# A two-layer transformer kernel on one core: gates by transfers, an earlier modulation step, and the order inside a step

## The chip, the cores and the metric

The kernel runs on one core of a Trainium2 chip. The metric is the device time of one execution in microseconds (us); lower is better. The program is one launch; all inputs lie in HBM.

## What is computed

Two transformer blocks, one after the other, over x of 16 sequences x 64 positions x 128 features in float32, with 16 heads of 8 features. Cut to what matters:

```
# block 0 (layer norm, eps 1e-5, gamma and beta from cond @ ln_w.T + ln_b)
x = x + attn(rope(q), rope(k), v of adaln1(x)) @ sa_out.T
x = x + attn(rope(q of adaln2(x)), rope(k), v of context) @ ca_out.T
x = x + gelu_exact(adaln3(x) @ w1.T + b1) @ w2.T + b2
# block 1 (layer norm, eps 1e-6)
shift_a, scale_a, gate_a, shift_m, scale_m, gate_m = split(silu(cond) @ W_mod + b_mod, 6)
x = x + gate_a * (attn(self, of ln(x) * (1 + scale_a) + shift_a) @ W_proj + b_proj)
x = x + attn(q of ln(x), k and v of ln(context)) @ W_cproj + b_cproj
x = x + gate_m * (gelu_tanh((ln(x) * (1 + scale_m) + shift_m) @ W_mlp1 + b_mlp1) @ W_mlp2 + b_mlp2)
```

## The kernel before, in words

The work is cut into 48 items: six kinds of sub-block (SELF0, CROSS0, FFN0, SELF1, CROSS1, FFN1) by eight pairs of sequences. An item g is kind g // 8 and pair g % 8; a pair fills 128 partitions (2 x 64 positions). Everything stays in SBUF: x, the context, all weights (w), and the tables.

The order is a software pipeline written out by hand. Each engine has its own loop over the same steps t = -2 .. 53 (`for t in steps()`), and in a step it does a fixed list of parts, each for an item that lies a fixed distance behind t. Engines run their lists in order and wait for one another by semaphores only. For item g: VectorE takes the statistics (`statistics`, L681 to L687) at step g - 2, GpSimd the inverse deviation rstd (`invert_deviation`, L408) and VectorE z (`normalise`, L699) at g - 1 (ScalarE makes z in `scale_and_shift`, L508, for items 2 to 15); TensorE transposes z into T_ps (`turn_input`, L873) at g and ScalarE writes xnT with scale and shift (`modulate`, L498, or L487 in CROSS1). At g + 1 TensorE projects (`project`), and VectorE turns q and k by the rope tables (`rope`, `rope_sum`, L712 and L723, SELF0 and CROSS0) or ScalarE copies them with a bias (L517). At g + 2 GpSimd spreads q over eight masked copies QM, two multiplies of 128x512 (`spread_q`, L399), and TensorE makes the scores in ST_ps. At g + 3 VectorE takes column maxima mk (`column_maxima`, L731) and joins them into mx by two small instructions (`join_maxima`, L741), and SyncE lays mx out as `flat` by a transfer (L363). At g + 4 TensorE subtracts the maxima (`take_maxima`, L955), ScalarE takes the exponentials P (L555) and TensorE weighs the values into O_ps (`weigh_values`). At g + 5 VectorE inverts the sums and divides (rden, o, L754 and L763), TensorE transposes o (`turn_output`, L983), ScalarE copies it to oT (`copy_output`, L565). At g + 6 TensorE makes the block's output (`block_output`) and VectorE adds it to x (`add_residual`, L780), in SELF1 and FFN1 after a multiply by the gate, gy (`gate_output`, L770).
The line of every TensorE matmul that goes by the helper `matmul` is L821.

A feed-forward item has its first product at g + 2, the gelu there or a step later, and its second product at g + 5. GpSimd also adds the output bias to x (`add_bias`, L430) and, in gated kinds, first multiplies it by the gate (L426). The tile O_ps is shared: `weigh_values` of item g waits until `copy_output` of item g - 1 has read it (`wait(pe, o_ready, a)`).

The order inside VectorE's step is: modulation or gate parts, column_maxima, rden and o, gate_output, join_maxima, add_residual, normalise(t + 1), rope(t - 1), statistics(t + 2). Inside ScalarE's step: exponentials(t - 4), modulate(t), copy_output(t - 5), then the copies of q, k and v, z, gelus. Inside GpSimd's: spread_q(t - 2), invert_deviation(t + 1), clear_context_values (a memset of 128x2304 and four small ones, at t = -1), add_bias(t - 2).

Modulation of block 1 at DIT_STEP = 21: at step 20 VectorE makes silu(cond); at the end of step 21 TensorE makes shifts and scales (8 instructions) and the two gate rows, each a matmul with wmod and one of a row of ones with the bias row; the results lie in the third bank of ST_ps, free while feed-forward items pass. At step 22 VectorE reads the shifts and scales and writes the gates as a rounded part and a remainder (`set_rows`). At steps 22 to 25 TensorE spreads them, two pairs a step, by matmuls with the 0/1 matrix `pairs` (`gates`), which ScalarE has rounded at step 21 (`round_pairs`, L472), and at steps 23 to 26 VectorE copies 128x512 into gate_rep (L639).

Start: SyncE queues x of pair 0, modulation weights of block 0, the first part of w (six blocks), x of the other pairs, the second part of w, ctxT and so on; ScalarE queues condT, vec, const, few, sel, row and the biases spread over partitions. Before its first step TensorE does three matmuls of 128x512 on a constant (`raise_clock`, each seen as two instructions), and two more after the modulation matmuls at t = -1; the transpose of item 0 is at t = 0.

Of the kernel before, what the change touches and what calls it, by code (L numbers as in the profile page):

```python
# [23 lines left out]
ALU = mybir.AluOpType  # L24
# [18 lines left out]
DIT_STEP = 21  # L43
# [21 lines left out]
W_PARTS = [(0, W_COLS["o0"][1]), (W_COLS["q1"][0], W_COLS["o1"][1]), (W_COLS["w1_2"][0], W_COLS["w2_2"][1]),  # L65
# [78 lines left out]
def build(nc, x_d, ctx_d, ctxT_d, condT_d, w_d, lnw_d, wmod_d, vec_d, row_d, const_d, few_d, out_d):  # L144
    with ExitStack() as stack:
# [17 lines left out]
        row = sb("row", [1, R_N])  # L163
        const = sb("const", [128, C_N])
        few = sb("few", [16, F_N])
# [8 lines left out]
        gate = sb("gate", [B, 2, 2 * D], F32R)  # L174
        pairs = sb("pairs", [B, PAIRS * 2 * S], F32R)
# [40 lines left out]
        loaded = {n: sem(f"loaded_{n}") for n in ("x0", "x", "ctx", "ctxT", "const", "few", "vec", "lnw0", "lnw", "mod", "row", "sel", "bias")}  # L216
# [18 lines left out]
        pairs_ready = sem("pairs_ready")  # L235
        gate_ps_done = sem("gate_ps_done")
        gate_ready = sem("gate_ready")
# [105 lines left out]
        def _(sp):  # L343
            x_v = x_d.rearrange("(p t) d -> t p d", p=PAIRS)
# [10 lines left out]
            sp.dma_start(wmod[:], wmod_d).then_inc(loaded["mod"], 16)  # L355
            sp.dma_start(ctx[:], ctx_d.rearrange("(p t) d -> t p d", p=PAIRS)).then_inc(loaded["ctx"], 16)
            for a in range(len(ATTN_ITEMS)):

                sp.wait_ge(mx_ready, 2 * a + 2)
                wait(sp, st_done, a - 1)  # L360
                if a == 0:
                    sp.wait_ge(flat_cleared, 1)
                sp.dma_start(flat[0:4, a % 2].bitcast(F32).rearrange("p (j q) -> p j q", q=32),  # L363
                             mx[:, a % 2].bitcast(F32)).then_inc(flat_ready[a % 2], 16)
# [8 lines left out]
        def _(pool):  # L373
# [41 lines left out]
            def add_bias(g):  # L415
# [6 lines left out]
                if kind(g) in (SELF1, FFN1):  # L422
                    m = gated_before(g)
                    pool.wait_ge(gate_ready, 2)
# [17 lines left out]
            for t in steps():  # L442
# [4 lines left out]
                if t == -1:  # L447
                    clear_context_values()
# [4 lines left out]
        def _(act):  # L453
            act.dma_start(condT[:], condT_d).then_inc(loaded["vec"], 16)
            act.dma_start(vec[:], vec_d).then_inc(loaded["vec"], 16)
            act.dma_start(const[:], const_d).then_inc(loaded["const"], 16)
            act.dma_start(few[:], few_d).then_inc(loaded["few"], 16)
            act.wait_ge(sel_cleared, 1)
            act.dma_start(sel[0:4].rearrange("p b c -> p (b c)"), few_d[0:4, F_SEL:F_SEL + 256]).then_inc(loaded["sel"], 16)
            act.dma_start(row[:], row_d).then_inc(loaded["row"], 16)  # L460
            act.dma_start(bias_rep[:].rearrange("p n d -> p (n d)"),
                          row_d[0:1, R_FB2:R_FB2 + 4 * D].broadcast_to([128, 4 * D])).then_inc(loaded["bias"], 16)
# [7 lines left out]

            def round_pairs():
                nc.scalar.activation(pairs[:], few[:, F_PAIR:F_PAIR + PAIRS * 2 * S], ACT.Identity).then_inc(pairs_ready, 1)  # L472
# [108 lines left out]
            for t in steps():  # L581
                if attn(t - 4):
                    exponentials(t - 4)
                if valid(t):
                    modulate(t)
                if attn(t - 5):
                    copy_output(t - 5)
# [10 lines left out]
                if t == DIT_STEP:  # L598
                    round_pairs()
# [6 lines left out]
        def _(dve):  # L606
# [10 lines left out]
            def set_modulation_dit():  # L617

                dve.wait_ge(mod_ps_done, 3)
                dve.wait_ge(rows_ps_done, 1)  # L620
# [8 lines left out]
            def set_rows():  # L629

                dve.wait_ge(rows_ps_done, 1)
                nc.vector.tensor_copy(gate[:, 0], ST_ps[:, 1024:1536][0:16, 256:512]).then_inc(rows_ready, 1)
                dve.wait_ge(rows_ready, 1)
                nc.vector.tensor_tensor(gate[:, 1], ST_ps[:, 1024:1536][0:16, 256:512], gate[:, 0].bitcast(F32),
                                        ALU.subtract).then_inc(rows_ready, 1)

            def spread_gates(n):
                dve.wait_ge(gate_ps_done, n + 1)
                nc.vector.tensor_copy(gate_rep[:, 2 * n:2 * n + 2].rearrange("p n a d -> p (n a d)"),  # L639
                                      ST_ps[:, 1024:1536]).then_inc(gate_ready, 1)  # L640
# [144 lines left out]
            for t in steps():  # L785
# [27 lines left out]
                if valid(t + 2):  # L813
                    statistics(t + 2)
                if t in (1, 2):
                    rope_context(t - 1)

        @block.tensor
        def _(pe):
# [14 lines left out]
            def modulation_dit():  # L834

                wait(pe, p_ready, attention_index(FFN0 * PAIRS))
                pe.wait_ge(loaded["mod"], 16)
                pe.wait_ge(silu_done, 1)
# [4 lines left out]
            def rows():  # L843

                ones = few[0:1, F_ONES:F_ONES + 128]
                pe.wait_ge(loaded["row"], 16)
                for n, (part, r) in enumerate(((2, R_GA), (5, R_GM))):
# [288 lines left out]
```

## Time and profile before

| | |
|---|---|
| median of three runs | 205.76 us (205.12 to 206.4) |
| profiled execution: its time | 204.38 us |
| its span (first to last instruction) | 202.6 us |
| TensorE matmuls busy | 185.9 us, 92% of the span |
| VectorE busy | 153.7 us, 76% |
| ScalarE busy | 127.6 us, 63% |
| GpSimd busy | 124.2 us, 61% |

Times in rows are us from the span's start. A timeline row is: start, us, engine, line, operation, out<-in, count; in square brackets the idle time of that engine before it and what ended it. PE is TensorE, PEld its weight loads, DVE VectorE, ACT ScalarE, POOL GpSimd, SP SyncE. A busy share is an average over stages with different limits, so a stage is read by itself.

### The profile page before, as it was taken

The numbers are of one execution on the slowest core, as the hardware profiler recorded it, in microseconds if no ns is written. First come the engines' busy times: TensorE is split into PE (matmuls) and PEld (weight loads), VectorE is DVE, ScalarE is ACT, GpSimd is POOL, SyncE is SP. The second block draws the span as 40 slices with busy tenths as digits, with TensorE's granted clock in tenths as the row PEclk, the third lists the DMA queues.
The fourth block names the chain that finished last, engine by engine and source line by source line (L and its number), as shares of the span: only waits on it lengthen the run. The fifth ranks groups of instructions, "written<-read, shape, count | busy, mean of one in ns | idle before, by whom it ended". The sixth has DMA issues, their size and how long they took to land.

```text
span 202.6 us, 6026 instructions
## 1 busy us (share of the span) xinstructions
PE 185.9 (92%) x2038; PEld 135.8 (67%) x2038; DVE 153.7 (76%) x494; ACT 127.6 (63%) x373; POOL 124.2 (61%) x197
## 2 busy tenths in 40 slices
PE   7799699999999998989999899999999999886994
PEld 3386467665765765769789476665776767675994
DVE  6477987889998999663565887999999988953533
ACT  2256576666466445388568877777656777469861
POOL 6467375556776775313045987888888866725520
PEclk9999999999999999996999999999999999999999
DMA  5995000000000000000000000000000000000001
GB/s 146 338 400 151 5 5 2 5 5 5 5 2 8 2 5 2 5 5 3 0 0 0 5 2 6 3 6 3 5 2 6 2 8 2 5 2 5 27 27 55
DMA packets 7512, 6.41 MB, mean 32 GB/s; under 512 B 2853, under 2 KB 6185, under 8 KB 7482
## 3 DMA queue, kind: packets, MB, share of 16 engines
q1 hardware_dynamic: 6864, 5.51, 9.0%
q10 hardware_dynamic: 618, 0.52, 0.8%
q8 instruction: 17, 0.28, 0.6%
q14 instruction: 13, 0.11, 0.2%
HBM read 5.23 MB, written 0.52 MB: 28 GB/s over the span
## 4 chain that ended last, share of the span: by engine, by line
PE 58%; DVE 17%; issue 9%; ACT 8%; DMA 5%; SPq 1%; DVEq 0%; ACTq 0%
PE ST_ps L821 17%; PE O_ps L821 14%; PE QK_ps L821 10%; PE ST_ps L955 7%; PE VY_ps L821 5%; DVE mk L731 3%; ACT P L555 3%; DMA x<-in_x 3%; DMA flat<-mx 2%; PE O_ps L983 2%; PE T_ps L873 2%; DVE turned L712 2%; ACT xnT L498 2%; DVE stats L681 2%; DVE o L763 1%
## 5 line engine op out<-in xcount | busy, mean ns | idle before, releaser
L399 POOL TENSOR_TENSOR QM<-qkT,const 128x512 f32<-128x512 f32 x64 | 65.5, 1044 | 34.3 <-DVE qkT L723 13.9
L555 ACT ACTIVATE P<-ST_ps 128x1024 f32<-128x1024 f32 x32 | 32.8, 1025 | 47.4 <-PE ST_ps L955 47.4
L408 POOL TENSOR_TENSOR rstd<-var,minus_half 128x1 f32<-128x1 f32 x56 | 30.9, 558 | 31.5 <-DVE var L687 31.5
L731 DVE TRANSPOSE_TENSOR_REDUCE mk<-ST_ps 128x32 f32<-128x1024 f32 x32 | 40.0, 1250 | 3.0 <-PE ST_ps L821 3.0
L821 PEld LDWEIGHTS O_ps<-VM,P 128*64 128x64 f32 x768 | 24.4, 138 | 19.4 <-issue 19.4
L821 PE MATMUL QK_ps<-xnT,w 128*128 128x128 f32 x224 | 33.7, 286 | 0.7 <-ACT hT L577 0.7
L498 ACT ACTIVATE xnT<-T_ps,mod_shift,mod_scale 128x64 f32<-128x64 f32 x80 | 28.2, 412 | 5.3 <-DVE mod_shift L614 3.8
L821 PEld LDWEIGHTS QK_ps<-xnT,w 128*128 128x128 f32 x224 | 28.9, 196 | 1.8 <-issue 1.0
L821 PE MATMUL O_ps<-VM,P 128*64 128x18 f32 x768 | 26.7, 212 | 1.2 <-ACT oT L565 1.2
L821 PE MATMUL ST_ps<-QM,qkT 64*64 64x512 f32 x192 | 26.3, 615 | 0.7 <-ACT P L555 0.7
L955 PE MATMUL ST_ps<-flat,negsel 128*128 128x512 f32 x64 | 23.5, 448 | 3.3 <-DMA flat<-mx 3.3
L699 DVE TENSOR_SCALAR z<-x,mv,rstd 128x128 f32<-128x128 f32 x34 | 14.6, 428 | 2.5 <-POOL rstd L408 2.2
L873 PE MATMUL T_ps<-const,z 128*128 128x128 f32 x56 | 14.6, 284 | 1.9 <-ACT xnT L498 1.9
L681 DVE BATCH_NORM_STATS2 stats<-x 128x6 f32<-128x128 f32 x48 | 13.7, 285 | 2.1 <-DMA x<-in_x 2.1
L741 DVE TENSOR_TENSOR mx<-mk 32x32 fp32r<-32x32 f32 x64 | 13.1, 205 | 2.0
L533 ACT ACTIVATE VM<-QK_ps 64x64 f32<-64x64 f32 x64 | 14.3, 223 | 0.6
L955 PEld LDWEIGHTS ST_ps<-flat,negsel 128*128 128x128 f32 x64 | 9.5, 188 | 5.2 <-DMA flat<-mx 4.4
L983 PE MATMUL O_ps<-const,o 128*128 128x128 f32 x32 | 10.2, 318 | 2.8 <-DVE o L763 2.5
L821 PE MATMUL VY_ps<-w,oT 128*128 128x128 f32 x64 | 12.7, 280 | 0.0
L780 DVE TENSOR_TENSOR x<-x,VY_ps 128x128 f32<-128x128 f32 x28 | 8.0, 287 | 5.9 <-PE VY_ps L821 5.3
L873 PEld LDWEIGHTS T_ps<-const,z 128*128 128x128 f32 x56 | 7.9, 141 | 6.8 <-DVE z L699 2.7
L821 PEld LDWEIGHTS O_ps<-ctx_VM,P 128*64 128x64 f32 x256 | 8.2, 138 | 6.3 <-issue 6.3
(91 smaller groups left out, 312.0 us busy)
## 6 DMA issues: line engine op xcount, KB each, us to landing
w<-in_w SPq DMA_DIRECT2D x2, 512.0 KB, 9.3
w<-in_w SPq DMA_DIRECT2D x2, 384.0 KB, 5.3
ctxT<-in_ctxT SPq DMA_DIRECT2D x1, 512.0 KB, 7.9
w<-in_w SPq DMA_DIRECT2D x2, 256.0 KB, 8.8
ctx<-in_ctx SPq DMA_DIRECT2D x1, 512.0 KB, 11.5
flat<-mx SPq DMA_DIRECT2D x32, 8.0 KB
out_x<-x SPq DMA_DIRECT2D x8, 64.0 KB, 1.6
x<-in_x SPq DMA_DIRECT2D x1, 448.0 KB, 6.1
```

Source lines behind the costliest of these rows:

```text
L399: nc.gpsimd.tensor_tensor(QM[:, a % 3, b], q, hp_mask, ALU.mult).then_inc(qm_ready, 1)
L408: nc.gpsimd.tensor_tensor(rstd[:, g % 2, i:i + 1], var[:, g % 2, i:i + 1], minus_half[:], ALU.pow).then_inc(rstd_done, 1)
L498: i = nc.scalar.activation(xnT[:, g % 3, 0, b], T_ps[:, S * b:S * b + S], ACT.Identity, scale=mod_scale[:, k, 2 * p + b:2 * p + b + 1], bi ...
L533: i = nc.scalar.activation(VM[at:at + 64, m % 4, b, :, VC * h2:VC * h2 + HD], value_tile(g)[64 * b:64 * b + 64, 64 * h2:64 * h2 + 64].rear ...
L555: nc.scalar.activation(P[:, a % 2].rearrange("p b h s -> p (b h s)"), ST_ps[:, 1024 * (a % 2):1024 * (a % 2) + 1024], ACT.Exp, scale=SCALE ...
L681: nc.vector.bn_stats(stats[:, g % 2, i], src[:, p]).then_inc(stats_done, 1)
L699: nc.vector.tensor_scalar(z[:, g % 2, i], src[:, p], mv[:, g % 2, i, 0:1], rstd[:, g % 2, i:i + 1], ALU.subtract, ALU.mult).then_inc(z_rea ...
L731: nc.vector.tensor_reduce(mk[:, a % 2], ST_ps[:, 1024 * (a % 2):1024 * (a % 2) + 1024].rearrange("p (j q) -> p q j", q=32), AX.X, ALU.max, ...
L821: return nc.tensor.matmul(out, lhsT, rhs, start=first, stop=last)
L873: mm = nc.tensor.transpose(T_ps[:, 128 * i:128 * i + 128], z[:, g % 2, i], ident)
L955: i = nc.tensor.matmul(ST_ps[:, at:at + 512], negsel[:, b], flat[:, a % 2], start=False, stop=True, skip_group_check=True)
L983: nc.tensor.transpose(O_ps[:, 384:512], o[:, a % 2], ident).then_inc(o_turned, 1)
```

## The change

Five edits. (1) The gates: TensorE makes the two rows without the bias, VectorE adds the bias (`gate_bias`, 16x256, loaded once), and SyncE spreads them with sixteen transfers of 64 partitions x 1 KB each from SBUF to SBUF, queued between the `flat` transfers of attention items 15 and 16. The matrix `pairs`, its rounding, the gate matmuls and the four copies go. (2) DIT_STEP is 20; silu at step 19; the row and modulation matmuls stand between `project` and `first_product` on TensorE, their readers at the end of VectorE's step 20. (3) ScalarE's `copy_output` stands ahead of `modulate`. (4) VectorE's `statistics(t + 2)` stands right behind `add_residual`, ahead of `normalise` and `rope`. (5) The start: other parts of w, `const` first on ScalarE's queue, the spread biases to SyncE's queue behind wmod, `few` and `row` not loaded, transpose of item 0 at t = -1 ahead of the modulation matmuls, three warm-up matmuls instead of five (two and one), GpSimd's memset of ctx_VM at t = 0.

```diff
-DIT_STEP = 21
+DIT_STEP = 20
...
-W_PARTS = [(0, W_COLS["o0"][1]), (W_COLS["q1"][0], W_COLS["o1"][1]), (W_COLS["w1_2"][0], W_COLS["w2_2"][1]),
+W_PARTS = [(0, W_COLS["v0"][1]), (W_COLS["o0"][0], W_COLS["o1"][1]), (W_COLS["w1_2"][0], W_COLS["w2_2"][1]),
...
+            def spread_gates():
+
+                sp.wait_ge(rows_ready, 1)
+                for q in range(PAIRS):
+                    for b in range(2):
+                        n = 2 * q + b
+                        sp.dma_start(gate_rep[64 * b:64 * b + 64, q].rearrange("p n d -> p (n d)"),
+                                     gate[n:n + 1].unsqueeze(1).broadcast_to([1, S, 2 * D])).then_inc(gate_loaded[q], 16)
...
+            sp.dma_start(bias_rep[:].rearrange("p n d -> p (n d)"),
+                         row_d[0:1, R_FB2:R_FB2 + 4 * D].broadcast_to([128, 4 * D])).then_inc(loaded["bias"], 16)
...
+                if a == 2 * PAIRS:
+                    spread_gates()
...
-                    pool.wait_ge(gate_ready, 2)
+                    pool.wait_ge(gate_loaded[p], 32)
...
-                if t == -1:
+                if t == 0:
                     clear_context_values()
...
+            act.dma_start(const[:], const_d).then_inc(loaded["const"], 16)
             act.dma_start(condT[:], condT_d).then_inc(loaded["vec"], 16)
             act.dma_start(vec[:], vec_d).then_inc(loaded["vec"], 16)
-            act.dma_start(const[:], const_d).then_inc(loaded["const"], 16)
-            act.dma_start(few[:], few_d).then_inc(loaded["few"], 16)
...
-            act.dma_start(row[:], row_d).then_inc(loaded["row"], 16)
...
+            act.dma_start(gate_bias[:], row_d[0:1, R_GA:R_GA + 2 * D].broadcast_to([B, 2 * D])).then_inc(loaded["gate_bias"], 16)
...
+                if attn(t - 5):
+                    copy_output(t - 5)
                 if valid(t):
                     modulate(t)
-                if attn(t - 5):
-                    copy_output(t - 5)
...
-                if t == DIT_STEP:
-                    round_pairs()
...
+                nc.vector.tensor_tensor(gate[:], ST_ps[:, 1024:1536][0:16, 256:512], gate_bias[:], ALU.add).then_inc(rows_ready, 1)
...
+                dve.wait_ge(gate_loaded[g % PAIRS], 32)
...
-                if t == DIT_STEP + 1:
-                    set_modulation_dit()
-                    set_rows()
-                if t in range(DIT_STEP + 2, DIT_STEP + 6):
-                    spread_gates(t - DIT_STEP - 2)
...
+                if valid(t + 2):
+                    statistics(t + 2)
                 if valid(t + 1) and not scaled(t + 1):
                     normalise(t + 1)
...
-                if valid(t + 2):
-                    statistics(t + 2)
...
+                if t == DIT_STEP:
+                    set_gates()
+                    set_modulation_dit()
...
+                for n, part in enumerate((2, 5)):
+                    i = matmul(ST_ps[:, 1024:1536][0:16, 256 + 128 * n:384 + 128 * n], siluT[:], wmod[:, 128 * part:128 * part + 128])
...
-            raise_clock(3)
+            raise_clock(2)
...
-                if valid(t):
-                    if t == 0:
-                        pe.wait_ge(loaded["const"], 16)
+                if t == -1:
+                    pe.wait_ge(loaded["const"], 16)
+                    turn_input(0)
+                if valid(t) and t > 0:
                     turn_input(t)
...
+                if t == DIT_STEP:
+                    rows()
+                    modulation_dit()
...
-                    raise_clock(2)
+                    raise_clock(1)
```

## Rows read from the trace of the kernel before

**Rows 1.** Windows: length, busy (instructions) by engine, granted clock, DMA share, GB/s.

```profile
29.54:48.44 18.90, 18.05 (x225) 12.89 (x225) 15.39 (x44) 12.17 (x37) 11.28 (x17) 1.00 0.02 4
48.44:79.52 31.08, 30.67 (x400) 20.42 (x400) 28.46 (x90) 16.21 (x39) 22.00 (x31) 1.00 0.02 4
90.00:95.00 5.00, 4.47 (x24) 4.12 (x23) 2.41 (x11) 4.55 (x18) 0.97 (x2) 0.66 0.01 3
130.64:161.32 30.68, 29.72 (x374) 20.66 (x372) 29.09 (x106) 21.09 (x65) 26.27 (x39) 1.00 0.02 4
```

**Rows 2.** Timeline of the first 10 us.

```profile
1.44 5.05 PE L821 MATMUL ST_ps<-warm 128*128 128x512 f32 x6 [1.44 <-DVE warm L782]
...
4.00 2.03 POOL L434 MEMSET ctx_VM<- 128x2304 f32 x1
4.09 2.01 DVE L699 TENSOR_SCALAR z<-x,mv,rstd 128x128 f32<-128x128 f32 x1 [0.74 <-POOL rstd L408]
...
8.20 0.29 DVE L681 BATCH_NORM_STATS2 stats<-x 128x6 f32<-128x128 f32 x1 [2.09 <-DMA x<-in_x]
...
9.31 0.70 ACT L498 ACTIVATE xnT<-T_ps,mod_shift,mod_scale 128x64 f32<-128x64 f32 x2 [3.82 <-DVE mod_shift L614]
```

**Rows 3.** Timeline, one step of SELF0, VectorE's rope and GpSimd's QM.

```profile
40.26 0.69 DVE L712 TENSOR_TENSOR turned<-QK_ps,const 128x512 f32<-128x512 f32 x1 [0.57 <-PE QK_ps L821]
...
41.55 2.05 POOL L399 TENSOR_TENSOR QM<-qkT,const 128x512 f32<-128x512 f32 x2 [1.81 <-PE ST_ps L821]
```

**Rows 4.** Timeline, one step of CROSS0, VectorE and GpSimd's QM.

```profile
57.02 0.42 DVE L712 TENSOR_TENSOR turned<-QK_ps,const 128x256 f32<-128x256 f32 x1
...
57.69 0.29 DVE L681 BATCH_NORM_STATS2 stats<-x 128x6 f32<-128x128 f32 x1
57.92 2.05 POOL L399 TENSOR_TENSOR QM<-qkT,const 128x512 f32<-128x512 f32 x2 [0.96 <-DVE qkT L723]
...
58.30 1.25 DVE L731 TRANSPOSE_TENSOR_REDUCE mk<-ST_ps 128x32 f32<-128x1024 f32 x1
...
60.05 0.40 DVE L741 TENSOR_TENSOR mx<-mk 32x32 fp32r<-32x32 f32 x2
```

**Rows 5.** Timeline at the start of SELF1: QM and the two mx instructions.

```profile
115.96 2.04 POOL L399 TENSOR_TENSOR QM<-qkT,const 128x512 f32<-128x512 f32 x2
...
117.37 0.89 DVE L741 TENSOR_TENSOR mx<-mk 32x32 fp32r<-32x32 f32 x2
```

**Rows 6.** The page's groups: busy, mean ns, idle before, releaser.

```profile
L780 DVE TENSOR_TENSOR x<-x,VY_ps 128x128 f32<-128x128 f32 x28 | 8.0, 287 | 5.9 <-PE VY_ps L821 5.3
```

**Rows 7.** Timeline, one step of CROSS1, VectorE and GpSimd's QM.

```profile
153.37 0.53 DVE L780 TENSOR_TENSOR x<-x,gy 128x128 f32<-128x128 f32 x1
...
154.08 0.34 DVE L699 TENSOR_SCALAR z<-ctx,mv,rstd 128x128 f32<-128x128 f32 x1
154.34 0.28 DVE L681 BATCH_NORM_STATS2 stats<-x 128x6 f32<-128x128 f32 x1
...
154.67 2.05 POOL L399 TENSOR_TENSOR QM<-qkT,const 128x512 f32<-128x512 f32 x2 [0.91 <-ACT qkT L517]
...
155.14 1.25 DVE L731 TRANSPOSE_TENSOR_REDUCE mk<-ST_ps 128x32 f32<-128x1024 f32 x1
```

**Rows 8.** Timeline of TensorE from the end of CROSS0 through FFN0.

```profile
88.92 1.11 PE L821 MATMUL O_ps<-ctx_VM,P 128*64 128x18 f32 x32 [0.63 <-ACT oT L565]
...
93.22 0.42 PE L873 MATMUL T_ps<-const,z 128*128 128x128 f32 x1
...
96.04 0.96 PE L821 MATMUL ST_ps<-siluT,wmod 128*128 128x16 f32 x8
...
98.21 0.33 PE L873 MATMUL T_ps<-const,z 128*128 128x128 f32 x1
...
102.96 0.73 PE L821 MATMUL ST_ps<-gate,pairs 16*128 16x256 f32 x4
```

**Rows 9.** The page's DMA issues: count, size of each, median us to landing.

```profile
out_x<-x SPq DMA_DIRECT2D x8, 64.0 KB, 1.6
```

More of the change, by code:

```diff
@@ L162, in build @@
         vec = sb("vec", [D, V_N])
-        row = sb("row", [1, R_N])
         const = sb("const", [128, C_N])
-        few = sb("few", [16, F_N])
+        gate_bias = sb("gate_bias", [B, 2 * D])
         condT = sb("condT", [D, B])
@@ L173, in build @@
         siluT = sb("siluT", [D, B])
-        gate = sb("gate", [B, 2, 2 * D], F32R)
-        pairs = sb("pairs", [B, PAIRS * 2 * S], F32R)
+        gate = sb("gate", [B, 2 * D])
         gate_rep = sb("gate_rep", [128, PAIRS, 2, D])
@@ L214, in build @@
         ident = const[:, C_ID:C_ID + 128]
-        loaded = {n: sem(f"loaded_{n}") for n in ("x0", "x", "ctx", "ctxT", "const", "few", "vec", "lnw0", "lnw", "mod", "row", "sel", "bias")}
+        loaded = {n: sem(f"loaded_{n}") for n in ("x0", "x", "ctx", "ctxT", "const", "vec", "lnw0", "lnw", "mod", "sel", "bias", "gate_bias")}
         w_loaded = [sem(f"w_loaded_{n}") for n in range(len(W_PARTS))]
@@ L234, in build @@
         rows_ready = sem("rows_ready")
-        pairs_ready = sem("pairs_ready")
-        gate_ps_done = sem("gate_ps_done")
-        gate_ready = sem("gate_ready")
+        gate_loaded = [sem(f"gate_loaded_{n}") for n in range(PAIRS)]
         sel_ready = sem("sel_ready")
@@ L469, in round_selectors @@
                 nc.scalar.activation(negsel[:], sel[:], ACT.Identity).then_inc(sel_ready, 1)
-            def round_pairs():
-                nc.scalar.activation(pairs[:], few[:, F_PAIR:F_PAIR + PAIRS * 2 * S], ACT.Identity).then_inc(pairs_ready, 1)
             def modulate(g):
@@ L619, in set_modulation_dit @@
                 dve.wait_ge(mod_ps_done, 3)
-                dve.wait_ge(rows_ps_done, 1)
                 for k, part in ((3, 0), (4, 3)):
@@ L627, in set_modulation_dit, with set_gates @@
                                             1.0, ALU.add, ALU.add).then_inc(mod_ready, 1)
-            def set_rows():
+            def set_gates():
                 dve.wait_ge(rows_ps_done, 1)
[L632 to L640, printed above, removed]
+                dve.wait_ge(mod_ps_done, 3)
+                dve.wait_ge(loaded["gate_bias"], 16)
+                nc.vector.tensor_tensor(gate[:], ST_ps[:, 1024:1536][0:16, 256:512], gate_bias[:], ALU.add).then_inc(rows_ready, 1)
             def silu():
@@ L834, in modulation_dit @@
             def modulation_dit():
-                wait(pe, p_ready, attention_index(FFN0 * PAIRS))
-                pe.wait_ge(loaded["mod"], 16)
-                pe.wait_ge(silu_done, 1)
                 for n, part in enumerate((0, 1, 3, 4)):
@@ L843, in rows @@
             def rows():
-                ones = few[0:1, F_ONES:F_ONES + 128]
-                pe.wait_ge(loaded["row"], 16)
-                for n, (part, r) in enumerate(((2, R_GA), (5, R_GM))):
-                    matmul(ST_ps[:, 1024:1536][0:16, 256 + 128 * n:384 + 128 * n], siluT[:], wmod[:, 128 * part:128 * part + 128], last=False)
-                    i = matmul(ST_ps[:, 1024:1536][0:16, 256 + 128 * n:384 + 128 * n], ones[:, 0:16], row[:, r:r + 128], first=False)
-                i.then_inc(rows_ps_done, 1)
-            def gates(n):
-                pe.wait_ge(rows_ready, 2)
-                pe.wait_ge(pairs_ready, 1)
-                pe.wait_ge(mod_ready, 10)
-                wait(pe, gate_ready, n)
-                for j in range(2):
-                    p = 2 * n + j
-                    for part in range(2):
-                        i = matmul(ST_ps[:, 1024:1536][:, 256 * j:256 * j + 256], pairs[:, 128 * p:128 * p + 128], gate[:, part],
-                                   part == 0, part == 1)
-                i.then_inc(gate_ps_done, 1)
+                wait(pe, p_ready, attention_index(FFN0 * PAIRS))
+                pe.wait_ge(loaded["mod"], 16)
+                pe.wait_ge(silu_done, 1)
+                for n, part in enumerate((2, 5)):
+                    i = matmul(ST_ps[:, 1024:1536][0:16, 256 + 128 * n:384 + 128 * n], siluT[:], wmod[:, 128 * part:128 * part + 128])
+                i.then_inc(rows_ps_done, 1)
             def turn_input(g):
@@ L931, in scores @@
                 if g == SELF1 * PAIRS + 1:
-                    pe.wait_ge(gate_ready, 4)
+                    pe.wait_ge(rows_ready, 1)
+                    pe.wait_ge(mod_ready, 10)
                 if kind(g) == CROSS0:
@@ L1060, in _ @@
                     weigh_values(t - 4)
-                if t == DIT_STEP:
-                    modulation_dit()
-                    rows()
-                if t in range(DIT_STEP + 1, DIT_STEP + 5):
-                    gates(t - DIT_STEP - 1)
 def _packed_weights(i):
```

2 lines of the change are left out of this document (removed).

## The prediction

> **What bounds the kernel now.** I read the windows of each stage first, then the timeline inside one step of each stage, engine by engine, then what ended the idle time. A step moves every engine on by one pair. In the first self-attention (steps 5 to 8) four steps take 18.90 us, 4.72 each, and TensorE is busy for 18.05; in the first cross-attention (steps 9 to 16) eight take 31.08, 3.89 each; in the second cross-attention (steps 31 to 37) seven take 30.68, 4.38 each, with VectorE busy for 29.09 [rows 1]. So TensorE and VectorE share the bound: where TensorE is nearly full, VectorE has little room, and an instruction that is only moved can turn from free to decisive. Between 90 and 95 us the granted clock is 0.66, a stretch at 1.2 instead of 2.4 GHz [rows 1]. I put the change together stage by stage against the profiled execution: span 202.6, time 204.38 (1.8 around the span); the median of the runs is 205.76, 1.4 above it.
>
> **Start: loads, `turn_input(0)`, memset, warm-ups.** Now the big load of x ends the wait for `statistics(1)` at 8.20; 1.11 later the first `xnT` starts at 9.31, because z of pair 0 and the modulation are long done [rows 2]. In the new order `statistics(1)` stands ahead of `normalise(0)` on VectorE, so z of pair 0 waits for that load, and TensorE puts `turn_input(0)` ahead of the modulation matmuls. From the load on, one after the other: statistics 0.61, z 0.34, transpose some 0.4, modulation matmuls 0.5, two `set_modulation` 0.4, waits 0.2: 2.45 instead of 1.11, so 1.3 later. The cleared memset no longer makes z of pair 0 last 2.01 instead of 0.34 (it ends 0.08 behind the memset that began at 4.00 [rows 2]), but it now starts behind rstd of pair 1 and does the same to z of pair 1, which costs about 0.5. TensorE has two warm-ups of 1.68 (six instructions took 5.05, 0.84 each, the time of 2 x 512 columns at 1.2 GHz [rows 2]), idles from about 4.9 to 8.6, and then runs its first projection, 0.9 at full speed, at half: +0.9, perhaps +1.8. Against it: up to 8.20 there go 1,024 KB of SyncE's queue (x, modulation weights, w, x) and some 200 KB of ScalarE's; 64 KB of w and about 60 KB of `few` leave, a tenth of what now takes 7.5 (0.7 to 8.2), of which I take 0.5. Some of the delay meets slack in the context steps. Bounds -0.3 and +3.0; I take +1.3.
>
> **Statistics behind the residual, first block.** By itself this looks right: the 0.61 from the start of `stats` to that of `mk` [rows 4] moves from the tight chain (turned, sum, stats, mk, rden, o, transpose) into VectorE's wait of 0.57 before `turned` [rows 3]. But the sum ends sooner, so that GpSimd's `QM` meets `join_maxima`. Where mx met it, two mx took 0.89 instead of 0.40 and ended 0.26 behind QM's end (115.96 + 2.04) [rows 5]. Now mx starts at 60.05, just behind QM's end at 59.97 [rows 4]. In the new order a ring closes: x add 0.29 and its semaphore 0.03 [rows 6], stats 0.61, `turned` to QM 0.90, QM 2.05 [rows 4], 0.25 to the end of the held mx: 4.13. In steps 15 and 16 a z of 0.26 stands in it as well: 4.39. That gives 6 x (4.13 - 3.89) + 2 x (4.39 - 3.89) = +2.4; I take +2.2. In steps 5 to 8 `turned` to QM is 1.29 [rows 3], the ring 4.52 against 4.72: -0.8 (TensorE's own work alone would allow 4.29, -1.7). Ends for the two together: -1.7 where the port holds nothing, +2.4.
>
> The Trainium skill says the same as a rule ("SBUF — State Buffer", section "Who interferes with whom"): a VectorE instruction with two SBUF inputs, or in a two-port mode, and a GpSimd instruction that reads SBUF exclude each other for the whole instruction. By it the sum is the one with the rings; a port that only shared its rate would leave -1.7 here. That the held mx ends with QM, four times in the trace (one is shown), agrees.
>
> **The same, second block.** In steps 31 to 37 VectorE does two z and two statistics. Now: x add, z, z (0.26 each), stats 0.80, mk; from add to mk 1.77. QM starts 1.30 behind the add, after both z [rows 7]. Now the z come last: add 0.32, stats 0.80, so the first z starts at 1.12 and passes, the second at 1.38, 0.08 behind QM's start. If it waits for the first of QM's two multiplies (1.04), mk starts at 2.34, +0.57 a step. The add, at 0.53 held by the bias add at present [rows 7], is free again, and VectorE's waits for TensorE of some 0.2 a step vanish: 4.73 against 4.38, seven times: +2.5. Below: the second z just gets ahead, 0. Above: GpSimd keeps the port over both multiplies, another 1.04: +9.7. The first is nearer, because mx got in 0.14 before QM's recorded end [rows 5], which leaves it a gap between the two. Steps with one z end it before QM: 0.
>
> **ScalarE copies first.** `weigh_values` waits 0.63 for oT behind `modulate` [rows 8], four times in all at the two changes to a feed-forward block (0.48, 0.63, 0.48, 0.72 in the waits of its line). Behind the second of each pair the table load and the gelus on ScalarE bind, so only the first passes on: -0.5 each. The modulation becomes 0.3 to 0.4 later, and that shows once, in the last block, where a transpose waits for it: +0.4. Sum -0.6.
>
> **Modulation and gates.** The modulation and row matmuls take 2.17 between 96.04 and the next transpose at 98.21 [rows 8]. One step sooner, without the two rows of ones (1.35 left), they lie in TensorE's wait for the gelu. From the transpose at 93.22 to that at 98.21 there are 4.99 now [rows 8]; without the 2.17, and with the half clock's 0.65 in that stretch gone, 2.15: -2.8. Then each of three steps loses a group of gate matmuls, 0.70 with its gaps [rows 8]: -2.1. The fourth is hidden, since GpSimd's chain (QM, rstd, z) takes over there: 0. ScalarE's rounding and VectorE's four copies were beside the path. Sum -4.9, or -3.5 if the half clock stays, -5.6 if the fourth counts.
> The sixteen transfers go by SyncE's queue, idle from the last flat of the first half (about 84) to the first of the second (about 109). At some 0.43 an issue they need 7, from about 92; transfers of the same 64 KB landed after 1.6 [rows 9]. If they overlap, as I take it, all are there by 102, and the first is wanted at about 106 (the gated bias, 111.5 now, less the gain): cost 0. If each had to end before the next, the last would land at 92 + 16 x 1.6 = 118, and the first flat of the second half, now at 114.8 and then at about 110, would wait behind them: +8.
>
> **Sum.** 1.3 + 2.2 - 0.8 + 2.5 - 0.6 - 4.9 = -0.3: 204.1 for the profiled execution, **205.5** for the median. A large gain in the feed-forward block is paid back on VectorE's port.
>
> **Rivals.**
> 1. The collisions do not form (the z and mx slip by, since small shifts of ScalarE move QM): the statistics then give -1.7 and the second block 0: 1.3 - 1.7 - 0.6 - 4.9 = -5.9, 199.9 for the median. For it: a margin of only 0.08 in the second block. Against it: the ring of the first block needs no race. Half of it (second block free, rings kept) gives -2.8, 203.0. Together 0.31.
> 2. Slower: GpSimd holds the port over both multiplies, and mk comes 1.6 later in seven steps. It decides from the moment the second z starts behind QM. +2.5 becomes +9.7: 212.7. For it: the two multiplies follow each other without a wait. Against it: the gap of 0.14. Chance 0.15.
> 3. The clock: the idle of the start, or TensorE waiting in the longer steps, brings more stretches at 1.2 GHz; each of 3.4 us costs up to 1.7: +2 to +3, about 208. Chance 0.12.
> 4. The change does not do what it says: the sixteen transfers go one after the other and the first flat of the second half lands behind them, +8: 213.5. Chance 0.04.
>
> **Chances.** The forecast case has 0.38. Rival 1 lies on the faster side (1%, 2.1 us, is about what a measurement of this kernel can tell), and so does a small part of the forecast case where the start costs less: faster 0.35. Within 1%: 0.36, from the forecast case and the rest of rival 1. Rivals 2 to 4 and the forecast with the start at its upper end: slower 0.29. The forecast's own range is 203.4 to 207.6; the range over the cases is 199.5 to 210.5, which leaves most of rival 2 out.
>
> **What would show it.** Transposes of the feed-forward block 2.0 instead of 2.7 apart, no gate matmuls; steps 9 to 14 at 4.13 with mx of 0.6 to 0.8 for two; a z of over 0.9 in steps 31 to 37; first `xnT` at about 10, with the first projection at half speed. Wrong would be: steps 9 to 16 still at 3.89 with both mx at 0.40 (rings absent), or z at 0.34 in the second block (rival 1), or z of about 2 (rival 2).

## The result, and the profile after

The changed kernel takes 231.6 us (four runs, 229.9 to 233.5) against 206.1 for the kernel before in the same job; the ratio is 1.124, 95% interval 1.117 to 1.132. That is slower by 12%, and outside my range. The ratios here and below use the fast executions alone, but the profiles of the changed kernel (at 233.5 the slowest of its four, 1.9 above their median), of e3, of e6 and of e12 are of slow ones, more than 1.5% above the fastest of the same kernel.

Where the time went is read from TensorE's transposes of z into T_ps, one for each item (in CROSS1 the first of two), in both traces: the start of an item's transpose after, less its start before. The item of a column is transposed at the step of the same number, so that "SELF0 over" stands at the step in which that stage has ended.

| item (stage) | 2 | 5 | 10 (SELF0 over) | 18 (CROSS0 over) | 26 (FFN0 over) | 29 | 31 | 39 (CROSS1 over) | 45 | 46 |
|---|---|---|---|---|---|---|---|---|---|---|
| later by, us | 4.5 | 4.6 | 4.1 | 6.8 | 1.4 | 19.9 | 19.4 | 28.0 | 27.7 | 29.2 |

So there are three large losses, 18.5 at the change to SELF1, 8.6 in CROSS1 and 4.5 in the start, two smaller ones, 2.7 in CROSS0 and 1.5 in the last block, and one gain, 5.4 in FFN0.

**The large one.** The page's slices (5.8 us each) and the windows show TensorE at nothing for two slices, while the DMA engines are busy and yet move only some 30 GB/s.

```profile
PE   6299789999989979999930089978887979897995
...
PEclk9999999999999999999995559997999999999799
DMA  6990000000000000057877700000000000000011
GB/s 151 389 346 4 1 6 6 2 6 1 6 3 4 6 1 7 1 19 31 33 38 36 27 6 1 7 3 4 1 6 1 6 3 6 1 6 4 11 34 45
```

```profile
100.00:105.00 5.00, 4.97 (x44) 4.81 (x44) 3.50 (x15) 4.00 (x16) 2.56 (x6) 1.00 0.76 26
...
125.00:130.00 5.00, 0.00 (x0) 0.00 (x0) 0.00 (x0) 0.00 (x0) 0.00 (x0) 0.50 0.79 37
...
135.00:140.00 5.00, 5.00 (x24) 3.42 (x22) 0.00 (x0) 2.96 (x9) 0.60 (x1) 0.53 0.01 3
```

The timelines of SyncE's queue and of TensorE, and the page's DMA issues, name it:

```profile
99.16 26.95 SPq L346 DMA_DIRECT2D gate_rep<-gate  x16
126.21 4.69 SPq L372 DMA_DIRECT2D flat<-mx  x2
```

```profile
116.14 1.70 PE L814 MATMUL ST_ps<-QM,qkT 64*64 64x512 f32 x8
134.16 1.22 PE L932 MATMUL ST_ps<-flat,negsel 128*128 128x512 f32 x2 [16.33 <-DMA flat<-mx]
```

```profile
gate_rep<-gate SPq DMA_DIRECT2D x16, 64.0 KB, 8.3
```

Sixteen issues take 26.95 us, 1.7 each where I had 0.43, and a transfer lands 8.3 after its issue where [rows 9] has 1.6. The trace lists the pieces too: 1,024 of 1 KB, from 100.4 to 133.6, 32 GB/s, half of them at 494 ns or more each. The first flat of the second half is issued behind the last of them, at 126.2, 9.2 after its mx was ready, and lands at 134, 8.0 later (2.1 in e4 below). TensorE has waited 16.33 us and then works at the lower of its clocks (granted 0.53 in the last window above); a stretch at that clock is called a half clock below.

**CROSS0.** One step of VectorE and GpSimd, against [rows 4] and [rows 5]:

```profile
65.89 0.29 DVE L775 TENSOR_TENSOR x<-x,VY_ps 128x128 f32<-128x128 f32 x1
...
66.22 0.29 DVE L675 BATCH_NORM_STATS2 stats<-x 128x6 f32<-128x128 f32 x1
...
66.84 0.42 DVE L706 TENSOR_TENSOR turned<-QK_ps,const 128x256 f32<-128x256 f32 x1
...
67.74 2.05 POOL L408 TENSOR_TENSOR QM<-qkT,const 128x512 f32<-128x512 f32 x2 [1.26 <-DVE qkT L717]
...
69.25 0.79 DVE L735 TENSOR_TENSOR mx<-mk 32x32 fp32r<-32x32 f32 x2
...
70.08 0.29 DVE L775 TENSOR_TENSOR x<-x,VY_ps 128x128 f32<-128x128 f32 x1
```

From add to add 4.19: the ring of the prediction (4.13), with two mx at 0.79 that end 0.25 behind QM.

**CROSS1.** Two steps in a row, against [rows 7]:

```profile
170.06 0.35 DVE L693 TENSOR_SCALAR z<-x,mv,rstd 128x128 f32<-128x128 f32 x1
170.32 1.07 DVE L693 TENSOR_SCALAR z<-ctx,mv,rstd 128x128 f32<-128x128 f32 x1
...
171.31 1.24 DVE L725 TRANSPOSE_TENSOR_REDUCE mk<-ST_ps 128x32 f32<-128x1024 f32 x1
...
174.98 1.14 DVE L693 TENSOR_SCALAR z<-x,mv,rstd 128x128 f32<-128x128 f32 x1
...
176.04 1.08 DVE L693 TENSOR_SCALAR z<-ctx,mv,rstd 128x128 f32<-128x128 f32 x1
...
177.05 1.24 DVE L725 TRANSPOSE_TENSOR_REDUCE mk<-ST_ps 128x32 f32<-128x1024 f32 x1
```

```profile
170.23 2.08 POOL L408 TENSOR_TENSOR QM<-qkT,const 128x512 f32<-128x512 f32 x2 [2.24 <-ACT qkT L520]
...
175.00 2.05 POOL L408 TENSOR_TENSOR QM<-qkT,const 128x512 f32<-128x512 f32 x2 [1.24 <-ACT qkT L520]
```

In the first step one z (1.07) waits for one multiply of QM; in the next, where QM starts 0.02 behind the first z, both wait, one multiply each (1.14 and 1.08). The distances of mk alternate: 5.74, 4.75, 5.74.

**The start**, against [rows 2]:

```profile
8.90 0.29 DVE L675 BATCH_NORM_STATS2 stats<-x 128x6 f32<-128x128 f32 x1 [5.09 <-DMA x<-in_x]
...
9.52 0.34 DVE L693 TENSOR_SCALAR z<-x,mv,rstd 128x128 f32<-128x128 f32 x1
...
10.22 2.02 POOL L443 MEMSET ctx_VM<- 128x2304 f32 x1
...
11.64 0.70 ACT L501 ACTIVATE xnT<-T_ps,mod_shift,mod_scale 128x64 f32<-128x64 f32 x2 [5.03 <-DVE mod_shift L615]
...
12.06 0.34 DVE L693 TENSOR_SCALAR z<-x,mv,rstd 128x128 f32<-128x128 f32 x1
```

The load of x lands at 8.88 (8.17 before), z of pair 0 waits for it, and the first xnT comes at 11.64 instead of 9.31.

### The profile page after: what moved, and what is told of

Its sections match the earlier page's. It is cut to its first block and busy times, and to the rows that moved or that the text cites. A ratio compares the mean times of both kernels' runs of the same rounds, so it can differ in the third digit from the quotient of the medians.

```text
span 231.7 us, 5996 instructions
## 1 busy us (share of the span) xinstructions
PE 190.1 (82%) x2014; PEld 137.4 (59%) x2014; DVE 164.1 (71%) x489; ACT 128.9 (56%) x372; POOL 124.6 (54%) x197
## 5 line engine op out<-in xcount | busy, mean ns | idle before, releaser
L932 PE MATMUL ST_ps<-flat,negsel 128*128 128x512 f32 x64 | 23.9, 455 | 18.5 <-DMA flat<-mx 18.4
L814 PE MATMUL QK_ps<-xnT,w 128*128 128x128 f32 x224 | 34.6, 291 | 1.0 <-ACT hT L580 0.9
L814 PEld LDWEIGHTS QK_ps<-xnT,w 128*128 128x128 f32 x224 | 29.8, 201 | 2.2 <-issue 1.5
L814 PE MATMUL ST_ps<-QM,qkT 64*64 64x512 f32 x192 | 28.1, 642 | 1.0 <-ACT P L558 0.8
L932 PEld LDWEIGHTS ST_ps<-flat,negsel 128*128 128x128 f32 x64 | 9.7, 191 | 20.9 <-DMA flat<-mx 19.7
L735 DVE TENSOR_TENSOR mx<-mk 32x32 fp32r<-32x32 f32 x64 | 20.2, 316 | 2.0
L693 DVE TENSOR_SCALAR z<-x,mv,rstd 128x128 f32<-128x128 f32 x34 | 15.5, 455 | 3.4 <-POOL rstd L417 3.4
L960 PEld LDWEIGHTS O_ps<-const,o 128*128 128x128 f32 x32 | 4.5, 141 | 14.2 <-DVE o L757 14.2
L520 ACT ACTIVATE qkT<-QK_ps,vec 128x128 f32<-128x128 f32 x32 | 10.2, 375 | 4.1 <-PE QK_ps L814 3.4
```

The source lines that it names most:

```text
L693: nc.vector.tensor_scalar(z[:, g % 2, i], src[:, p], mv[:, g % 2, i, 0:1], rstd[:, g % 2, i:i + 1], ALU.subtract, ALU.mult).then_inc(z_rea ...
L735: nc.vector.tensor_tensor(mx[32 * c:32 * c + 32, a % 2], mk[64 * c:64 * c + 32, a % 2], mk[64 * c + 32:64 * c + 64, a % 2], ALU.max).then_ ...
L814: return nc.tensor.matmul(out, lhsT, rhs, start=first, stop=last)
L932: i = nc.tensor.matmul(ST_ps[:, at:at + 512], negsel[:, b], flat[:, a % 2], start=False, stop=True, skip_group_check=True)
L960: nc.tensor.transpose(O_ps[:, 384:512], o[:, a % 2], ident).then_inc(o_turned, 1)
```

## The experiments

Times are medians; the ratio is to the kernel before on the same chip. Before lay at 205.0 to 206.0 in these jobs. "Later by" is read from the transposes as above. All kernels from e1 to e4, e9 and e10 are the changed kernel with one thing altered.

**e1: the gates by matmul again.**

```diff
-                 sp.dma_start(gate_rep[64 * b:64 * b + 64, q]..., gate[n:n + 1]...broadcast_to([1, S, 2 * D]))
+                if t in range(DIT_STEP + 1, DIT_STEP + 5):
+                    gates(t - DIT_STEP - 1)
```

> The changed kernel with the gates spread by TensorE and copied by VectorE as before (two rows with a matmul of ones, rounding, four groups, from step 21 on); all its other edits stay. Theory A (the sixteen transfers hold up the first flat of the second half): the stall of some 18 us between items 26 and 29 goes, three groups of 0.7 come back; 231.6 - 18 + 2 = 215 to 216. Rival (the stall has another cause, e.g. the first step of SELF1 itself, or returns later): 225 or more.

218.9, ratio 1.067 (1.060 to 1.074). The stall between items 26 and 29 is gone (3.9 to 4.6 later instead of 1.4 to 19.9), so the transfers are its cause. It lies above my 215 to 216. Its steps in the feed-forward block are 2.71 to 2.88 again, 2.7 longer over four, and half clocks stand in it that e4, below, lacks (6.8 instead of 5.3 at item 33) or that the changed kernel lacks (5.5 instead of 4.0 at item 5). My 18 was also read in the profile, which is 1.9 longer than the median from which I took it.

**e2: the same sixteen transfers from 64 partitions** (the gate values are left out).

```diff
-                                     gate[n:n + 1].unsqueeze(1).broadcast_to([1, S, 2 * D]))
+                                     bias_rep[64 * b:64 * b + 64, 2 * (q % 2):2 * (q % 2) + 2].rearrange("p n d -> p (n d)"))
```

> The changed kernel with the sixteen transfers' source taken from 64 partitions of the spread biases (1 KB each) instead of one partition of the gates: same count, same bytes, same 1 KB pieces, same queue. It leaves the gate values out. Theory A1 (slow because each transfer reads one partition only): pieces of 494 ns fall to 100 ns or less, transfers land about 0.5 to 2 us apart and end before the first flat is wanted; 213 to 215. Rival A2 (slow because of 1 KB pieces, SBUF to SBUF, or because of sixteen issues on one queue): pieces stay near 500 ns and the time near 231.

215.0, ratio 1.039 (1.026 to 1.053). The same bytes in the same pieces take 11.0 us, 95 GB/s, 71 ns a piece (median). Neither the pieces of 1 KB nor the sixteen issues (0.6 us each, one 1.5) make the 33 us; A2 falls.

```profile
gate_rep<-bias_rep SPq DMA_DIRECT2D x16, 64.0 KB, 2.0
```

**e9 and e10: four sources, 4 partitions apart or side by side.** All sixteen transfers read the same four partitions; both kernels leave out the right gate values.

```diff
-                                     gate[n:n + 1].unsqueeze(1).broadcast_to([1, S, 2 * D]))
+                                     gate[0:16:4].unsqueeze(1).broadcast_to([4, S // 4, 2 * D]))   # e9
+                                     gate[0:4].unsqueeze(1).broadcast_to([4, S // 4, 2 * D]))      # e10
```

> The changed kernel with each of the sixteen transfers reading four partitions, 0, 4, 8 and 12, 16 pieces of 1 KB from each; count, bytes and pieces stay. It leaves the right gate values out. Theory P (the limit, 33 GB/s in the profile of the changed kernel, belongs to a group of neighbouring partitions): four groups give up to four times the rate, pieces of about 125 ns, the transfers end some 10 us after the first, no stall, 215 (as with the sources in 64 partitions). Rival Q (what is slow is that engines of one transfer stand in one row, one after the other): pieces between 300 and 494 ns, 222 to 231.

> The same with partitions 0, 1, 2 and 3 as the sources. Theory P: four neighbours share one group, so nothing is gained: pieces stay near 494 ns, the MB takes some 32 us, 230 to 232. Rival R (the limit is one partition's own): as fast as the sources 4 apart, 215. The Trainium skill (SBUF — State Buffer, section Door 1: The DMA port swizzle) has it that partitions 0 to 3 share one port of 27.2 GB/s and that 0, 4, 8 and 12 lie on four.

e9 takes 213.9, e10 241.1 (two runs each). The sixteen issues in each:

```profile
98.26 9.96 SPq L346 DMA_DIRECT2D gate_rep<-gate  x16
```

```profile
97.50 39.56 SPq L346 DMA_DIRECT2D gate_rep<-gate  x16
```

The MB moves at 90 GB/s from four partitions apart (46 ns a piece) and at 23 GB/s from four neighbours; 241.1 lies above my 230 to 232. The piece of e10 is at 139 ns, not the 494 I expected: on average 3.2 pieces are under way in it, against 12.3 in the changed kernel, so fewer share the slow source, and each is done sooner. In e9 it is 4.3, so the two compare, and with 16 at work e10 might have reached the 32 GB/s of one partition. The limit belongs to a group of neighbouring partitions, not to one partition and not to a transfer. It is also not the number of groups read in all that counts: the changed kernel reads partitions 0 to 15, e9 only 0, 4, 8 and 12 of them. In the changed kernel each transfer reads one partition, and the four or so under way at a time (8.3 us to landing, 2.1 apart) read neighbours. The same sixteen transfers in another order were not run. The Trainium skill has the rule ("SBUF — State Buffer", section "Door 1: The DMA port swizzle"): sixteen ports for DMA of 27.2 GB/s each, partitions 0 to 3 on one, 0, 4, 8 and 12 on four. Another page of the Trainium skill has the reason for the 3 and 4 ("DMA: Bandwidth & Descriptors", section "Rules for kernel authors"): the outermost dimension of an access pattern, four here, sets how many engines at most work on a transfer. The two runs agree with both, as far as pieces under way show it (3.2 and 4.3 on average). The 32 GB/s of the changed kernel lie above the figure for one port, the 23 of e10 below it.

**e4: the gates by way of HBM.**

```diff
+                sp.dma_start(gate_d, gate[:]).then_inc(gate_stored, 16)
+                sp.wait_ge(gate_stored, 16)
+                for h in range(2):
+                    for b in range(2):
+                        sp.dma_start(gate_rep[64 * b:64 * b + 64, 4 * h:4 * h + 4]...,
+                                     gate_d...[:, b, 4 * h:4 * h + 4].broadcast_to([S, 4, 2 * D]))
```

> The changed kernel with the gates written once to HBM (16 KB) and read back by four transfers of 64 partitions x 4 rows of 1 KB (256 KB each). Theory A1 (one SBUF partition as the source is the limit): the MB comes at the rate of an ordinary load (over 100 GB/s), all gates there some 10 us after the rows, no stall; 213 to 215. Rival (one source row repeated is slow from HBM too, or 1 KB pieces are): the first flat still waits, 225 or more.

215.1, ratio 1.049 (1.041 to 1.058).

```profile
gate_rep<-gate_scratch SPq DMA_DIRECT2D x4, 256.0 KB, 4.4
...
gate_scratch<-gate SPq DMA_DIRECT2D x1, 16.0 KB, 1.5
```

All gates lie there at 107.7, 6 us before the first is wanted, and FFN0 gains 5.3 (6.4 later to 1.0). This is what the prediction had in mind with "cost 0". From item 26 to 29 it still loses 0.8, as e2 does, so that much of the 18.5 has nothing to do with the transfers.

**e3 and e13: the statistics at their old place in the changed kernel, and at the new place alone in the kernel before.**

```diff
-                if valid(t + 2):
-                    statistics(t + 2)
                 if valid(t + 1) and not scaled(t + 1):
                     normalise(t + 1)
                 if attn(t - 1) and kind(t - 1) in ROPE:
                     rope(t - 1)
                     rope_sum(t - 1)
+                if valid(t + 2):
+                    statistics(t + 2)
```

> The changed kernel with VectorE's statistics(t + 2) back behind normalise and rope. Theory C (they push z and mx into GpSimd's QM and put z of pair 0 behind the load of x): CROSS1 steps fall from 5.2 to 4.4 (-8), CROSS0 from 4.2 to 3.9 (-2.7), SELF0 +0.4, start -3; 231.6 - 13 = 218 to 219. Rival (the long steps come from the clock and the shifted phases after the stall, not from the order): 229 to 232, steps of CROSS1 still above 5.

223.9, ratio 1.080 (1.067 to 1.093). Items 11 to 18 stay exactly 4.2 later (steps of 3.91), and items 35 to 39 at 19.7 to 20.0. One collision remains, 2.9 at item 34 (shown with e8). The start did not get better by 3: item 2 is 3.2 later instead of 4.5, since z of pair 0 is free but the memset now holds z of pair 1, and another 1.6 is lost at item 5 with a half clock. This part of the theory fell.

> The kernel before with statistics(t + 2) behind the residual and nothing else. Theory C (the rings form whatever the phase of the rest): CROSS0 +2.7, CROSS1 +7 to +8, SELF0 -1: 205.0 + 9 = 214. Rival (the z of CROSS1 fall behind QM's start only because the other edits shift ScalarE): CROSS1 below +3, 207 to 209.

216.1, ratio 1.052 (1.047 to 1.058): beside the transfers this edit is the costly one. Later by: 2.3 at item 6, 1.7 at 10 (-0.7), 4.1 at 18 (+2.5), 3.0 at 31, 11.7 at 39 (+8.7), with mk again 5.73, 4.76 and 5.73 apart. The rival falls: the collisions need nothing of the other edits.

**e5 to e8: the start.** e5 has the gates over HBM and the statistics at the old place; e6 to e8 undo more.

```diff
-            raise_clock(2)          # and raise_clock(1): e6, e8
+            raise_clock(3)          # and raise_clock(2)
...
-                if t == 0:          # e7, e8
+                if t == -1:
                     clear_context_values()
```

e8 also has the transpose of item 0 at step 0, the parts of w and the order of ScalarE's loads as before.

> The changed kernel with the gates over HBM and the statistics at their old place; what is left of the change is the earlier modulation, the copies first and the start. If the two costs add (theories A and C): 215.1 - 8 (CROSS1) - 2.7 (CROSS0) + 0.4 (SELF0) = 204.8; items 11 to 18 keep a constant distance to before, and so do items 32 to 39. If they overlap (the shifted phases, not the order, made the steps of CROSS1 long): 209 or more.

> e5 with the five warm-up matmuls of before (three and two) instead of three. Theory D1 (the start is late because TensorE falls to half clock while it waits for x, and again at 28 to 32 us): the first projection back at 1.1 us, item 5 some 2 to 4 us earlier, 201 to 203. Rival D2 (the wait for x and z decides, whatever the clock): within 0.7 of e5, since the gap between the warm-ups and the transpose of item 1 is still there.

> e5 with the memset of ctx_VM back at step -1. Theory D3 (the memset, begun behind rstd of pair 1, holds z of pair 1 for its 2.0 us): item 1 and item 2 come 1 to 1.5 us earlier, 203.5; z of pair 0 is the one that is held, to no effect. Rival: within 0.5 of e5, since the half clock makes up for it.

> e5 with the whole start of before (order of ScalarE's loads, the parts of w, transpose of item 0 at step 0, five warm-ups, early memset; few and row still not loaded, the spread biases still on SyncE's queue). Theory D (the start edits cost 4 us by item 5, of which nothing is given back): 204.8 - 4.2 = 200.6, clock full in the first 30 us. Rival (the start meets slack later): 203 or more.

| | time | ratio | x lands | transpose of item 1, behind x | item 1 to item 2 | item 5, later by |
|---|---|---|---|---|---|---|
| before | | | 8.17 | 1.98 | 3.97 | |
| after | 231.6 | 1.124 | 8.88 | 3.93 | 5.78 | 4.6 |
| e5 | 205.5 | 0.997 (0.991 to 1.002) | 7.56 | 3.46 | 6.00 | 2.9 |
| e6 | 203.7 | 0.986 (0.976 to 0.996) | 8.20 | 3.46 | 5.57 | 3.2 |
| e7 | 202.8 | 0.988 (0.980 to 0.996) | 8.51 | 1.98 | 5.93 | 2.4 |
| e8 | 201.6 | 0.979 (0.969 to 0.989) | 7.67 | 1.98 | 3.97 | -0.4 |

e5 shows that the two costs add. In it the memset does to z of pair 1 what it did to z of pair 0 in [rows 2]:

```profile
8.86 2.02 POOL L445 MEMSET ctx_VM<- 128x2304 f32 x1
8.95 2.02 DVE L695 TENSOR_SCALAR z<-x,mv,rstd 128x128 f32<-128x128 f32 x1 [0.36 <-POOL rstd L419]
```

That is 1.5, gone in e7 (D3). The half clock costs 2.0 between items 1 and 2. It stands in the profile of e6 (five warm-ups, TensorE still waits 2.71 for z) and in that of e7 (early memset, three warm-ups, 1.84), and not in that of e8, where the whole start is as before and TensorE waits 1.20. That would fit a share for each of D1 and D2, but it is not shown, since each kernel has one profile: over all of them, the way from item 1 to item 2 takes 5.1 to 6.0 in eight of ten with the new start or a part of it, and 3.97 in six of eight with the old (e13 and e14 have 5.6 and 5.7). The old start makes the half clock rarer at most. The times of e6 and e7 overlap in their intervals; their order is told by the items, not by the medians.

**e11, e14 and e15: the copies first.** e11 is e8 with the copies behind `modulate`; e14 the kernel before with the copies first alone; e15 is e8 with

```diff
-                if attn(t - 5):
+                if attn(t - 5) and t < 24:
                     copy_output(t - 5)
                 if valid(t):
                     modulate(t)
+                if attn(t - 5) and t >= 24:
+                    copy_output(t - 5)
```

> e8 (gates over HBM, statistics and start as before, earlier modulation) with ScalarE's copy_output back behind modulate. Theory (copies first is worth 0.6: 0.5 at each change to a feed-forward block, less 0.4 in the last block): 0.5 slower in items 18 to 21, and the last block 0.4 faster or, if the later xnT is what starts its half clock, 1.4 faster; 200.5 to 202. Rival: nothing moves, within 0.2 item by item.

> The kernel before with ScalarE's copies ahead of modulate and nothing else. Prediction's term: -0.5 at each change to a feed-forward block, +0.4 in the last: -0.6. Rival E (it costs where it wasn't looked for: a z is held at the change to CROSS1 and a half clock follows, 2.5; a half clock in the last block, 1.3): +1.5 to +3.

> e8 with the copies first in steps up to 23 and behind modulate after that. If the loss of the copies sits in the second half (rival E): FFN0 as in e8, then 4.8 instead of 7.1 at item 34 and no half clock in the last block: 198 to 199.5. If the 7.1 comes from the phase after FFN0, whatever the copies do: as e8, 201.6.

e11 takes 201.2, ratio 0.982 (0.977 to 0.987): no difference from e8 in the whole, but not item by item. From item 18 to 22, e8 gains 3.1, e11 2.7. Then e8 has a step of 7.1 at item 34 and one of 3.6 at item 46, where e11 has 4.8 and 2.3. e11 started 1.8 later (granted clock 0.59 from 24 to 28 us, where nothing was changed), so the totals hide this. The step of e8 is one more collision, 0.08 ahead of QM, and what follows it (granted clock 0.66 from 135 to 140 us):

```profile
131.42 1.21 DVE L695 TENSOR_SCALAR z<-ctx,mv,rstd 128x128 f32<-128x128 f32 x1
131.50 2.05 POOL L410 TENSOR_TENSOR QM<-qkT,const 128x512 f32<-128x512 f32 x2
...
135.12 0.48 PE L962 MATMUL O_ps<-const,o 128*128 128x128 f32 x1 [1.39 <-DVE o L759]
```

The profiles of e3, e5 to e7 and e12, which also have the copies first in the second half, show the same step of 7.1 to 7.3.

e14 gives 205.3, ratio 1.000 (0.996 to 1.004). In its profile FFN0 gives 1.1 and FFN1 1.1 by item 44; then xnT waits behind oT (-0.9 at item 45) and a half clock follows (-0.6 at item 46). That half clock costs 0.4 to 1.5 in the kernels with the copies first; the profiles of e5, e7 and e9 are without it. Alone the copies bring no collision in CROSS1: rival E held for the last block, and not for the other place, which needs the phase that the rest sets. e15 takes 199.9, ratio 0.974 (0.969 to 0.980), with 4.8 at item 34 and 2.4 at item 46, so neither the collision nor the half clock. Item by item the loss of e8 sat in the second half; the intervals of the two still overlap.

**e12 and e16: the statistics early in steps 4 to 8 only**, on e8 and on e15.

```diff
+                if t in range(4, 9):
+                    statistics(t + 2)
                 if valid(t + 1) and not scaled(t + 1):
...
-                if valid(t + 2):
+                if valid(t + 2) and t not in range(4, 9):
                     statistics(t + 2)
```

> e8 with the statistics behind the residual in steps 4 to 8 only. Theory C (the ring through the x add and QM is 4.52 to 4.58 in SELF0 against 4.72, and the ring of CROSS0 does not form once the order is back): items 6 to 9 come 0.5 to 0.8 earlier and keep that to the end: 201. Rival (the gain is given back at the change to CROSS0, or SELF0 itself starts later): the same as e8 from item 10 on.

> e15 with the statistics behind the residual in steps 4 to 8 as in e12. What e12 showed (items 6 to 10 some 1.1 earlier, kept in CROSS0) on top of e15: 197 to 198.5; if the phase of CROSS1 turns with it, 200 or more.

200.3, ratio 0.975 (0.970 to 0.980), and 200.0, ratio 0.972 (0.967 to 0.977). In the profile of e12, SELF0 gives 1.3 (1.1 later at item 5, 0.2 earlier at item 10), more than the 0.5 to 0.8 expected, but a half clock stands ahead of it; CROSS0 keeps it, so the rival falls. In e16 SELF0 gives 0.65 that CROSS0 keeps, but the last block has a half clock (2.9 at item 46) that e15 lacks. e15 and e16 can't be told apart. Both are 2.6 to 2.8% faster than the kernel before and have the lowest medians of the study, though their intervals overlap those of e8, e11 and e12.

## Why the prediction was wrong

The sum was -0.3 and the profile shows +29.1 (span 231.7 against 202.6); the medians lie 25.5 apart.

- **The sixteen transfers, "cost 0": the step that failed.** It cost 17.7 in the profile (18.5 less the 0.8 that e2 and e4 lose there too), 2.1 of it for the half clock behind the late flat (6.5 instead of 4.4 at item 29), and some 16.5 by the medians (231.6 against 215.0 and 215.1). I took the landing of 64 KB from out_x [rows 9], which reads all 128 partitions, and asked only whether transfers overlap. They do overlap, and it doesn't help, because each reads one partition and those under way together read neighbours (e9 and e10). Rival 4 had the mechanism, the flat queued behind them, with +8 and a chance of 0.04; its own length (16 x 1.6) was from the same row. At 2.1 us a transfer, from 100 instead of 92, it would have said 133. My issues of 0.43 were short too: even in e2 and e9 they take 0.6 to 0.7. The sign of it stood in the diff: one partition named as the source of each transfer, and neighbours one after the other. How much a queue of its own would have spared the flat was not run.
- **The second block, +2.5: mis-sized, 8.6 (8.7 alone in e13).** The step with one held z is 4.75, as forecast (4.73). What was missing is the step after it: there QM starts together with the first z, and each of the two z waits for one multiply, 5.74. I set "one multiply" against "both multiplies at once" as rivals for all steps; instead, steps with one multiply and steps with two alternate. That the late mk of one step brings about the meeting in the next is my reading. A half clock adds 1.4 at item 33, of which 0.6 is given back at item 34: e2 and e4, without it, lose 7.8 in this stage.
- **The start, +1.3: mis-sized, 4.5.** Transpose of item 1 2.0 later behind the load (I had 1.8 with the memset, which just missed z of pair 1 here), the half clock 1.8, the upper of my two figures, and x landing 0.7 later where I had -0.5. That last part is not settled: with the new order x landed at 7.6 to 8.9 (mean 8.3 of ten executions), with the old at 7.5 to 8.3 (8.0 of eight). Nothing speaks for the 0.5 that I gave it.
- **First block, -0.8 and +2.2: right**, -0.6 and +2.7 (-0.7 and +2.5 in e13), by the ring that was worked out (4.19 a step against 4.13). The trace agrees with the rule of the Trainium skill cited there ("SBUF — State Buffer", section "Who interferes with whom"): nothing of the -1.7 of a shared port is seen.
- **Modulation and gates, -4.9: right in size up to item 26**, 5.4 with the copies' part, 5.3 in e4; 0.8 of it is given back by item 29, which was not in the sum. The gate groups cost 2.7 over four steps in e1, of which 0.3 comes back at item 26, against my 2.1.
- **The copies, -0.6: not seen in the time** (1.000 alone). Each change to a feed-forward block gives 0.4 (e8 against e11) to 1.2, about as forecast or more; the wait for xnT in the last block costs 0.9 and not 0.4, and the half clock behind it was not in the sum.
- Without the transfers the change would have been at 215, slower by 4 to 5% (e2, e4): close to rival 2's price, by another way. The range ended at 210.5, though the upper bounds of these two terms alone (+3.0 and +9.7) reach beyond 214.

## What to carry to other kernels

Before rows are spread by transfers, look at the SBUF partitions that those under way at the same time read: a MB from one partition a transfer, neighbours in a row, took 33 us here, from 64 partitions a transfer 11, by way of HBM 7. When a transfer is queued ahead of a small one that an engine waits for, the small one pays for all of it. When VectorE and GpSimd meet in a step, work out two steps in a row: the delay moves the next meeting; and an edit that helps one stage (statistics in SELF0, copies in FFN0) can be bound to that stage.

## What the runs showed of the hardware that was not expected

- Copies inside SBUF run at 32 GB/s when each transfer reads one partition and neighbours follow each other, from four neighbours, with fewer pieces under way, at 23, from four partitions 4 apart at 90, from 64 partitions at 95; by way of HBM at 143 (e4). The 90 and 95 may be held by the issues: sixteen take 10 and 11 us there. Where the source is slow, SyncE's issues slow down too, to 1.7 us each in the mean and 2.7 in e10 from the fourth on, so that the queue itself is blocked.
- VectorE gets in between two GpSimd multiplies that follow each other without a gap, once in each: the two z end 0.1 behind the end of the first and of the second.
- A granted clock of 1.00 can mean that the trace holds no record. In the changed kernel the first record of the clock is at 16.8 us, and the windows ahead of it print 1.00, while the first projection takes 1.91 instead of 1.13; in e4, which has records there, the same 1.91 stands beside 0.64. There the durations are the surer sign.
